# Expert weights fetched ahead of the token gathers, the second layer norm reduced to centring, and the shared blocks reordered

### What is the reference?

```python
def xattn(h, ids, C):                       # C: (4, 256, 256), used as Wg, Wu and Wd
    e = minimum(clip(ids, 0, 12499) // 3125, 3)
    y_e = (silu(h @ C[e].T) * (h @ C[e].T)) @ C[e].T
    return y_e                              # of the token's own expert e

def ffn(h):                                 # h: 1024 x 256
    s = sigmoid(h @ router_weight.T)        # 16 scores
    # 4 groups of 4 experts; keep 2 groups by the sum of their two best (s + bias); then top 2 experts
    w = s[top2] / (sum(s[top2]) + 1e-20)
    routed = sum_k w[k] * relu(h @ w_up[k])**2 @ w_down[k]      # 256 -> 128 -> 256
    return routed + relu(h @ shared_up)**2 @ shared_down        # 256 -> 512 -> 256

x = x + xattn(layernorm(x), ids, C)
x = x + ffn(layernorm(x))                   # layernorm: (x - mean) / sqrt(var + 1e-5)
```

### Which lines change?

GpSimd issues the loads of WU and WD before its eight gathers of x instead of behind them. The ring of attention weights is six deep instead of four, and the ring of routed weights now lies in the same memory. The first norm is done in groups of 1, 2, 3 and 2 tiles instead of 2, 3 and 3.

The second norm is no longer applied to the rows. GpSimd subtracts the mean alone, TensorE transposes and routes each centred tile inside the loop over attention pairs, and the factor 1/sqrt(var + eps) is multiplied into the logits, and its square into the shared output and the weights of the routed output (relu squared makes it a square). VectorE computes it for all eight tiles in one chain at the end. `invert_rows` comes ahead of the last shared block, and two instead of four shared output tiles come ahead of the routed pairs, six behind them. GpSimd's constants are made in another order, and the first steps wait for those that they read only.

```diff
-LN1_GROUPS = [(0, 2), (2, 5), (5, NT)]
-LN2_GROUPS = [(0, CT), (CT, NT)]
-NW1, NW2 = 4, 6
-SD_EARLY = 4
+LN1_GROUPS = [(0, 1), (1, 3), (3, 6), (6, NT)]
+NW1, NW2 = 6, 6
+SD_EARLY = 2
...
-        W2 = sb("W2", [P, NW2, KB * F2])
+        W2 = W1[:, 0:NW2 // 2, :].rearrange("p n (h w) -> p (n h) w", h=2)
...
-            for c, (t0, t1) in enumerate(LN2_GROUPS):
-                for t in range(t0, t1):
-                    sp.wait_ge(normed2[t], 1)
-                sp.dma_start(table_t[:, t0:t1, :], XN[:, t0:t1, :]).then_inc(table_out, 16)
+            for t in range(NT):
+                sp.wait_ge(centred, t + 1)
+                sp.dma_start(table_t[:, t, :], XN[:, t, :]).then_inc(table_out, 16)
...
+            pool.dma_start(WU[:].rearrange("p (e k f) -> p e k f", e=E2, k=KB),
+                           w_up.rearrange("e (k p) f -> p e k f", p=P)).then_inc(wu_in, 16)
+            pool.dma_start(WD[:].rearrange("p (e d) -> p e d", e=E2),
+                           w_down.rearrange("e p d -> p e d")).then_inc(wd_in, 16)
             pool.wait_ge(tokens_ready, 1)
             for t in range(NT):
                 pool.indirect_dma_start(
                     X[:, t * D:(t + 1) * D], None, x_rows,
                     bass.IndirectOffsetOnAxis(ap=token_of[:, t:t + 1], axis=0),
                     bounds_check=TOKENS - 1, oob_is_err=False).then_inc(x_in[t], 16)
-            pool.dma_start(WU[:].rearrange("p (e k f) -> p e k f", e=E2, k=KB),
-                           w_up.rearrange("e (k p) f -> p e k f", p=P)).then_inc(wu_in, 16)
-            pool.dma_start(WD[:].rearrange("p (e d) -> p e d", e=E2),
-                           w_down.rearrange("e p d -> p e d")).then_inc(wd_in, 16)
             pool.wait_ge(scaled1, len(LN1_GROUPS))
             for q in range(4):
                 pool.memset(Y[:, q * NR * D // 4:(q + 1) * NR * D // 4], 0.0).then_inc(y_zero, 1)
-
-            pool.wait_ge(table_out, 16 * len(LN2_GROUPS))
+            pool.wait_ge(xt_moved, NT)
+            for t in range(NT):
+                pool.wait_ge(mean_ready, t + 1)
+                pool.tensor_scalar(XN[:, t, :], X[:, t * D:(t + 1) * D], mv[:, t, 0:1], None, ALU.subtract
+                                   ).then_inc(centred, 1)
+
+            pool.wait_ge(table_out, 16 * NT)
...
@@ -368,6 +378,7 @@
                 last.then_inc(inverted1, 1)
 
             def transpose_w(e):
+                pe.wait_ge(consts, CONSTS)
                 pe.wait_ge(ctx_in[e // 2], 16)
                 for kb in range(KB):
...
             def transpose_x2(t):
-                pe.wait_ge(normed2[t], 1)
+                pe.wait_ge(centred, t + 1)
                 pe.wait_ge(xt_saved, NT + t - 1)
...
-            def route(c):
-                t0, t1 = LN2_GROUPS[c]
-                pe.wait_ge(rw_saved, 1)
...
+            def route(t):
+                if t == 0:
+                    pe.wait_ge(rw_saved, 1)
                     pe.wait_ge(pairs1_ready, 2)
-                for t in range(t0, t1):
-                    pe.wait_ge(xt_saved, NT + t + 1)
-                    for kb in range(KB):
-                        last = pe.matmul(LOGITS[:, t * E2:(t + 1) * E2], XT2[:, kb, t * P:(t + 1) * P], RT[:, kb, :],
-                                         start=(kb == 0), stop=(kb == KB - 1))
+                pe.wait_ge(xt_saved, NT + t + 1)
+                for kb in range(KB):
+                    last = pe.matmul(LOGITS[:, t * E2:(t + 1) * E2], XT2[:, kb, t * P:(t + 1) * P], RT[:, kb, :],
+                                     start=(kb == 0), stop=(kb == KB - 1))
                 last.then_inc(logits_ready, 1)
...
             pe.wait_ge(pairs1_ready, 1)
             e = pair_experts(mybir.EngineType.PE, e_reg1, 0, NP1, NT - 1, E1 - 1)
             transpose_x1(0)
+            hidden(0, e[0])
             transpose_x1(1)
-            hidden(0, e[0])
+            transpose_x1(2)
             hidden(1, e[1])
             project(0)
-            for t in range(*LN1_GROUPS[1]):
-                transpose_x1(t)
             hidden(2, e[2])
             project(1)
+            for t in range(*LN1_GROUPS[2]):
+                transpose_x1(t)
             hidden(3, e[3])
             project(2)
             hidden(4, e[4])
             project(3)
-            for t in range(*LN1_GROUPS[2]):
+            hidden(5, e[5])
+            project(4)
+            for t in range(*LN1_GROUPS[3]):
                 transpose_x1(t)
-            for n in range(5, NP1):
+            for n in range(6, NP1):
                 hidden(n, e[n])
                 project(n - 1)
+                transpose_x2(n - 6)
+                if n > 6:
+                    route(n - 7)
             project(NP1 - 1)
-            for t in range(*LN2_GROUPS[0]):
+            for t in range(5, NT):
                 transpose_x2(t)
-            route(0)
-            shared_up_block(0)
-            for t in range(*LN2_GROUPS[1]):
-                transpose_x2(t)
-            route(1)
-            for m in range(1, 5):
+                route(t - 1)
+            route(NT - 1)
+            for m in range(5):
                 shared_up_block(m)
             rank_rows()
-            for m in range(5, 2 * SB):
-                shared_up_block(m)
+            shared_up_block(5)
+            shared_up_block(6)
+            invert_rows()
+            shared_up_block(7)
             shared_down_tile(0)
-            invert_rows()
-            shared_down_tile(1)
             pe.wait_ge(wd_in, 16)
             pe.wait_ge(pairs2_ready, 1)
-            e = pair_experts(mybir.EngineType.PE, e_reg2, 0, NP2, NR - 1, E2 - 1)
-            for t in range(2, SD_EARLY):
-                shared_down_tile(t)
+            e = pair_experts(mybir.EngineType.PE, e_reg2, 0, 12, NR - 1, E2 - 1)
+            shared_down_tile(1)
+            e += pair_experts(mybir.EngineType.PE, e_reg2, 12, NP2, NR - 1, E2 - 1)
             transpose_slots(0)
             transpose_slots(1)
             for n in range(NP2 + 1):
@@ -581,10 +591,10 @@
...
-            def norm_start(t0, t1):
+            def norm_means(t0, t1):
                 settle()
                 for t in range(t0, t1):
                     then(V.bn_aggr(mv[:, t, :], stats[:, t, :]))
                 settle()
+
+            def norm_start(t0, t1):
                 cs = slice(t0, t1)
...
+            def norm_shift(t0, t1):
+                cs = slice(t0, t1)
+                V.scalar_tensor_tensor(out=shift[:, cs], in0=mv[:, cs, 0], scalar=-1.0, in1=rstd[:, cs], op0=ALU.mult,
+                                       op1=ALU.mult).then_inc(scaled1, 1)
+
+            def apply_norm(t):
                 V.tensor_scalar(XN[:, t, :], X[:, t * D:(t + 1) * D], mv[:, t, 0:1], rstd[:, t:t + 1], ALU.subtract,
-                                ALU.mult).then_inc(normed[t], 1)
+                                ALU.mult).then_inc(normed1[t], 1)
+
+            def centre(t):
+                settle()
+                V.bn_aggr(mv[:, t, :], stats[:, t, :]).then_inc(mean_ready, 1)
+
+            def scale_logits():
+                dve.wait_ge(logits_ready, NT)
+                V.tensor_tensor(scaled_logits[:], LOGITS.rearrange("p (t e) -> p t e", e=E2),
+                                rstd[:].unsqueeze(2).broadcast_to([P, NT, E2]), ALU.mult).then_inc(logits_scaled, 1)
+                then(V.tensor_tensor(rstd_squared[:], rstd[:], rstd[:], ALU.mult))
 
             def gate(n):
                 dve.wait_ge(h_free, n + 1)
@@ -813,12 +827,13 @@
             def add_shared(t):
                 use = y_use(t)
...
             def add_shared(t):
                 use = y_use(t)
                 dve.wait_ge(y_ready, use + 1)
-                V.tensor_tensor(X[:, t * D:(t + 1) * D], YB[use % 2][:, 0:D], X[:, t * D:(t + 1) * D], ALU.add
-                                ).then_inc(y_free, 1)
+                V.scalar_tensor_tensor(out=X[:, t * D:(t + 1) * D], in0=YB[use % 2][:, 0:D],
+                                       scalar=rstd_squared[:, t:t + 1], in1=X[:, t * D:(t + 1) * D],
+                                       op0=ALU.mult, op1=ALU.add).then_inc(y_free, 1)
...
-                then(V.tensor_tensor(weight[:], pv[:], psum_w[:].unsqueeze(1).broadcast_to([P, K2, NT]), ALU.mult))
+                link(V.tensor_tensor(weight[:], pv[:], psum_w[:].unsqueeze(1).broadcast_to([P, K2, NT]), ALU.mult))
+                then(V.tensor_tensor(weight[:], weight[:], rstd_squared[:].unsqueeze(1).broadcast_to([P, K2, NT]),
+                                     ALU.mult))
...
             for n in range(E1 - 1, NP1):
                 if n + 1 < NP1:
                     gate(n + 1)
-                if n == CT + E1 - 1:
-                    norm_start(*LN2_GROUPS[0])
-                if n == CT + E1:
-                    norm_guess(*LN2_GROUPS[0])
-                if n == CT + E1 + 1:
-                    norm_end(*LN2_GROUPS[0], scaled2)
-                    dve.wait_ge(scaled2, 1)
-                    for t in range(2, CT):
```

(155 more changed lines are left out.)

### What did one profiled run look like?

How to read it: one execution, slowest core, us unless ns; L and a number is a source line. 1 busy time by engine, 2 the same in 40 slices (tenths; PEclk the granted TensorE clock), 3 DMA queues, 4 the chain that set the end, 5 groups by cost and what they waited for, 6 DMA issues and landing times.

```text
span 149.8 us, 2417 instructions
## 1 busy us (share of the span) xinstructions
PE 104.7 (70%) x579; PEld 81.1 (54%) x579; DVE 84.0 (56%) x297; ACT 47.5 (32%) x121; POOL 58.1 (39%) x83
## 2 busy tenths in 40 slices
PE   0660198839999599999952999999999999400000
PEld 0550184736897377454642778898888868200000
DVE  0852976523377980888387116666778752238600
ACT  3230138344333445775600035556222200000000
POOL 7047790071000000000047777700077777407760
PEclk9999999987999999999997589999999999955555
DMA  3868549999430044000006737744356322289320
GB/s 87 278 212 287 195 89 281 293 353 360 167 139 1 2 147 140 0 0 0 0 20 189 211 112 193 217 156 146 138 202 231 134 98 95 86 249 352 117 98 24
DMA packets 13804, 22.85 MB, mean 153 GB/s; under 512 B 2000, under 2 KB 8544, under 8 KB 13792
## 3 DMA queue, kind: packets, MB, share of 16 engines
q1 hardware_dynamic: 10432, 12.22, 24.1%
q0 software_dynamic: 3360, 10.49, 22.8%
HBM read 11.56 MB, written 4.19 MB: 105 GB/s over the span
## 4 chain that ended last, share of the span: by engine, by line
PE 52%; DVE 14%; DMA 12%; POOL 7%; issue 7%; ACT 2%; POOLq 1%; SPq 1%; DVEq 0%; ACTq 0%
PE Y L514 10%; PE H L506 9%; PE H L458 9%; PE H L422 6%; PE Y L469 6%; DMA W<-WT 5%; PE T L388 5%; PE Y L433 4%; POOL routed L344 3%; DMA XS<-routed 3%; DMA X<-in_x,token_of 2%; PE M L447 2%; POOL out L349 2%; DVE X L990 2%; DMA routed<-Y,dest 2%
## 5 line engine op out<-in xcount | busy, mean ns | idle before, releaser
L338 POOL DMA_INDIRECT XS<-table,source x16 | 16.1, 1005 | 46.7 <-DVE source L892 42.1
L344 POOL DMA_INDIRECT routed<-Y,dest x16 | 15.8, 987 | 16.2 <-DVE Y L906 12.9
L469 PE MATMUL Y<-sd,GS 128*128 128x256 f32 x64 | 17.5, 436 | 4.3 <-DVE X L816 4.3
L514 PE MATMUL Y<-WD,AT 128*128 (+1 forms) x62 | 19.5, 396 | 0.4 <-DVE AT L899 0.3
L506 PE MATMUL H<-XST,W 128*128 (+1 forms) x124 | 19.4, 279 | 0.3 <-issue 0.3
L469 PEld LDWEIGHTS Y<-sd,GS 128*128 128x128 f32 x64 | 13.9, 222 | 7.7 <-issue 5.5
L506 PEld LDWEIGHTS H<-XST,W 128*128 128x128 f32 x124 | 16.5, 191 | 2.8 <-issue 1.5
L906 DVE SCALAR_TENSOR_TENSOR Y<-Y,mask 128x256 f32 (+1 forms) x31 | 15.0, 484 | 5.0 <-PE Y L514 2.2
L422 PE MATMUL H<-XT,W 128*128 (+1 forms) x88 | 14.1, 315 | 3.0 <-DMA W<-WT 2.8
L422 PEld LDWEIGHTS H<-XT,W 128*128 128x128 f32 x88 | 13.1, 224 | 4.9 <-issue 4.7
L458 PE MATMUL H<-XT,su 128*128 128x512 f32 x32 | 14.5, 600 | 0.0
(11 more groups left out here) (146 smaller groups left out, 144.5 us busy)
## 6 DMA issues: line engine op xcount, KB each, us to landing
W<-WU SPq DMA_DIRECT2D x31, 128.0 KB
W<-WT SPq DMA_DIRECT2D x11, 256.0 KB, 3.6
WU<-in_L_ffn_w_up POOLq DMA_DIRECT2D x1, 2048.0 KB, 11.8
WD<-in_L_ffn_w_down POOLq DMA_DIRECT2D x1, 2048.0 KB, 18.2
XS<-routed SPq DMA_DIRECT2D x8, 256.0 KB, 4.6
ctx_raw<-in_ctx SPq DMA_DIRECT2D x2, 512.0 KB, 4.2
table<-XN SPq DMA_DIRECT2D x2, 512.0 KB, 3.1
su<-in_L_ffn_shared_up SPq DMA_DIRECT2D x1, 512.0 KB, 6.3
```

Source lines behind the costliest of these rows:

```text
L338: pool.indirect_dma_start(XS[:, r, :], None, table, bass.IndirectOffsetOnAxis(ap=source[:, r:r + 1], axis=0), bounds_check=TOKENS - 1, oob ...
L344: pool.indirect_dma_start(routed, bass.IndirectOffsetOnAxis(ap=dest[:, r:r + 1], axis=0), Y[:, r * D:(r + 1) * D], None, bounds_check=ROWS ...
L469: last = pe.matmul(YB[use % 2][:, 0:D], GS[:, c * SB + ib, j * P:(j + 1) * P], sd[:, ib, :], start=(ib == 0), stop=(ib == SB - 1))
L514: pe.matmul(YB[use % 2][:, 0:D], AT[:, n % 2, :], WD[:, bass.ds(e * D, D)], start=True, stop=True).then_inc(y_ready, 1)
```

### How fast was the old version?

| what | before |
|---|---|
| median of 3 runs | 153.43 us (151.6 to 179.34) |
| the profiled execution's own time | 151.54 us |
| its span in the trace | 149.8 us |
| TensorE busy | 104.7 us (70%) |
| VectorE busy | 84.0 us (56%) |
| ScalarE busy | 47.5 us (32%) |
| GpSimd busy | 58.1 us (39%) |
| granted TensorE clock, mean | 0.904 |
| granted clock, 75 to 88 us | 0.74 |
| mean DMA share and rate, 24 to 32 us | 1.03, 309 GB/s |

### What happened to the run time?

Run time went up by 6.7%.

The new kernel takes 164.35 us (median of 4 runs, 161.68 to 165.27) where the kernel before takes 152.82 us (median of 4). The ratio is 1.067, with a 95% interval of 1.045 to 1.089: slower. The ratio is formed from the faster executions of each kernel (161.68 and 163.67 us of the new one, which puts the loss at about 10 us), while the profiled execution of the new kernel took 165.04 us, so the 13.5 us between its span of 163.3 us and the 149.8 us before are some 3 us more than the change costs.

A forecast was written before the change was run, and what follows sets the result against it. Two stretches decide: TensorE's wait for x and expert weights, and the stretch before the routed pairs. About 152.5 minus 2 minus 4.5 gives 146 us, stated as 146.5; range 142.5 to 152.

The forecast's parts named there:

- The landing of x: Front of the kernel: x tile 0 lands at 20 to 27 us, behind WU and WD, and the first pair runs at 26.
- a delay of 6.7 us: Front: the first attention pair runs at 26 us instead of 19.3, 6.7 us later than before.
- The mechanism: Front: WU and WD are issued first, at about 4 us, and the gathers of x stand behind them in the same queue.
- 20 us for the 4 MB alone: Front: WU and WD, served one behind the other, need about 20 us of the queues.
- 8.2 us for a wait: Attention pairs: the 8.2 us stall for the fifth pair's weights goes, with nothing big left to compete and a deeper ring.
- The removal of the second norm's chain ahead of the router: Between last attention pair and router: the chain goes, its transposes move into the pair loop, about 1.8 us gained.
- the short wait: Start of the attention pairs: the new first group adds a short wait, about 1.5 us lost by guess.
- The stretch before the routed pairs: Second stretch: earlier inversion gives about 2 us, one shared tile instead of two saves 3.5; 5.5 us, row gathers may take one.
- The row that was taken for tile 0: Front of the kernel before: tile 0 of x was read as landed at about 14.2 us, the first pairs running at 19.3.
- its strongest rival: Loads share the queues evenly, x lands at 29 us or later, time 154 to 156 us; chance of slower 0.13.

### Why was the prediction wrong?

The main cause: GpSimd's gathers of x were served behind the 4 MB that GpSimd had issued just before them, and all of the kernel stands behind x. Tile 0 of x was taken up at 30.20 us instead of 12.19, and the first attention pair ran 15.2 us later. With nothing but the two loads put back behind the gathers the kernel took 146.31 us instead of 164.35, and the old kernel with nothing but the move took 162.33 us instead of 153.13.

**The landing of x, forecast at 20 to 27 us with the first pair at 26, was the step that failed first.** Tile 0 landed at 30.2 us and the first pair ran at 34.55, so a delay of 6.7 us in the sum came out as 15.2. The mechanism was named rightly: with the 4 MB issued by ScalarE instead, tile 0 landed 7.8 us after its issue rather than 22.0, under the same load. The size was not. The forecast counted 20 us for the 4 MB alone. Before x can land, all that shares the DMA engines with the weights has to move too: 1 MB of attention weights, 1 MB of shared weights, and six copies of 256 KB, issued by SyncE, beside the 4.2 MB. That makes about 7.9 MB, and the engines moved 292 GB/s over the first 30 us, or 8.8 MB, some of it x. The forecast took a landing between the case in which GpSimd's queue goes first and the one in which the queues share. The trace shows the second: WD landed at about 29.95 us and x at 30.18. The Trainium skill, on the page "DMA: Bandwidth & Descriptors", section "Queues, rings and completion order", says that each engine consumes one ring's descriptors in order and goes round robin between the rings that have work. The trace agrees with the first half, in that the gather landed just behind the WD of its own queue. It fits the second: WD took 23.8 us beside the copies that SyncE had asked for, where it had taken 18.2 before.

There is a slip besides. In the kernel before, 5.1 us passed from the landing at 14.23 us to the first pair at 19.30. From a landing in the middle of 20 to 27 us that leads to about 28.6, and not to 26.

**The sum credited 8.2 us for a wait that cost TensorE 2.8.** The prediction read it from the chain, where the load of the fifth pair's weights stands as one piece of 8.16 us from 23.81 on. TensorE's own timeline in the kernel before shows that it worked on pairs three and four until 29.46 us of that:

```profile
28.43 1.03 PE L433 MATMUL Y<-W,G 128*128 128x256 f32 x4
32.29 1.98 PE L422 MATMUL H<-XT,W 128*128 x8 [2.83 <-DMA W<-WT]
34.06 1.91 PE L433 MATMUL Y<-W,G 128*128 128x256 f32 x4
37.17 1.15 PE L422 MATMUL H<-XT,W 128*128 x8
```

The pair behind the wait also ran slowly, at a granted clock of 0.57 from 32 to 36 us: its two pieces took 1.98 and 1.91 us, where those of other pairs took 1.15 and 1.03. In all, the move alone, in the old kernel, made the stretch of attention pairs shorter by 3.5 us. Moreover, the wait was gone without the move: in the new kernel with the gathers first, TensorE had no wait for attention weights. The ring of six is the likely reason, but it was not tried by itself. So even the gain that was meant to pay for the later x did not need it.

**The removal of the second norm's chain ahead of the router, forecast to gain 1.8 us, gained behind the pairs and lost more among them.** The fair measure is the old kernel with the move alone, in which the wait for weights is gone too. From the end of the last attention projection to the choice of experts it took 9.5 us, the new kernel 4.9. But the attention pairs themselves took 28.1 us there and 34.1 in the new kernel (34.55 to 68.68). About 2.3 of these 6 us lie between the first pair and the second, which waits for tile 1: the short wait that the forecast had expected of the new first group. Another 2.5 are the transposes and the routing that now run between pairs. From the first pair to the choice this is a loss of 1.5 us; against the kernel before, with its wait for weights, it is a gain of 2.0 (39.0 us instead of 41.0), where the forecast had 8.2 plus 1.8 less 1.5.

**The stretch before the routed pairs came out as forecast, but its gain was in part only moved.** From the choice to the first routed pair took 23.1 us instead of 28.3: 5.2 us against 5.5 forecast. The inversion ran right behind its last input, and one shared tile instead of two stood behind the pairing. It would have been more, but the matmuls that rank the rows now queue behind five shared blocks in one piece of 10.14 us, and VectorE waited 3.3 us for them.

From the first routed pair to the last addition took 38.1 us instead of 33.3, so 4.8 of the 5.2 us were given back. Before, the two shared tiles behind the pairing had taken up two costs. VectorE loaded its registers for 3.46 us from 82.0 us on, while TensorE worked on these tiles. And it was they that ran at a low granted clock, 0.57 from 81 to 88 us, after TensorE had waited 4.28 us; the routed pairs then ran at 1.00 (88 to 98 us). Now VectorE loads its registers for 2.74 us right after the first pair has started, and TensorE waits 2.06 us for its product. The pairs behind it run at a granted clock of 0.50 (100 to 106 us), at 2.13 us from one to the next, where later ones take 1.10. By these rows the wait makes 2.1 us and the slow pairs about 3, which is an estimate that no run isolates. With the gathers first the same stretch took 37.4 us (78.06 to 115.50), so most of this belongs to the rearrangement and not to the move.

TensorE's timeline in the kernel before (start us, us, and in brackets its idle time before):

```profile
81.29 6.53 PE L469 MATMUL Y<-sd,GS 128*128 128x256 f32 x16 [4.28 <-DVE X L816]
```

And in the new kernel:

```profile
100.12 1.22 PE L521 MATMUL Y<-WD,AT 128*128 128x256 f32 x2 [2.06 <-DVE AT L916]
103.70 1.06 PE L513 MATMUL H<-XST,W 128*128 x4
108.23 0.61 PE L513 MATMUL H<-XST,W 128*128 x4
```

**The row that was taken for tile 0 was tile 1.** The chain's gather issued at 10.70 us is the second one; tile 0 had been taken up at 12.19 us. With a group of its own for tile 0 and the gathers first, the first pair ran at 15.66 us instead of 19.30; 0.9 of that comes from the gather, issued at 8.35 us instead of 9.21. But the second pair's piece ended at 22.15 us instead of 22.69, so most of the start won is lost again in the wait for tile 1.

The forecast named as its strongest rival the one that happened, x landing at 29 us or later, but its time of 154 to 156 us was built on the same credits. With the terms as measured (15.2 - 2.0 - 5.2 + 4.8 + 0.7) the span is 13.5 us longer than that of the kernel before.

### What carries over to other kernels?

Loads that are needed late must not be issued ahead of small ones that start the work in the same queue, even if the queue would be idle: 2 MB in front cost 9 us of the whole time here (one execution), 4 MB 16 to 18. To say when the last transfer of a full queue lands, while the other queues are busy too, add up all bytes that every queue has asked for by then and divide by the rate that the profile shows for full engines. And a DMA piece in the chain of work is not idle time: read the idle time of the engine that waited, here 2.83 us of a piece of 8.16. Last, work taken off the path may have hidden something: here two shared tiles had covered a register load and borne the low clock, and with one tile left in their place the routed pairs paid for both.

### What was not expected of the hardware?

- The queue that held the large loads mattered for a small transfer's own time: tile 0 of x landed 7.8 us after its issue with the 4 MB in ScalarE's queue and 22.0 us with them in GpSimd's own. The Trainium skill, on the page "DMA: Bandwidth & Descriptors", section "Issuing engines are not separate DMA queues", says that starting transfers on several engines saves only the sequencer's time. For the sum of the bytes that holds here (311 and 319 GB/s); for one small transfer it does not, and the measurement decides.
- ScalarE issued the first 2 MB in 0.88 us, but the second held it for 11.37 us; GpSimd issued the same two in 1.86 and 1.22 us. Why is not settled by these runs.
- The granted clock of an idle TensorE was recorded differently in two traces: 1.00 from 10 to 30 us in the new kernel's, and 0.63 and then 0.50 in that of the old kernel with the move. This need not be a trait of the kernels: the mean clocks of the new kernel's four executions were 0.93, 0.85, 0.93 and 0.84, and those of the other 0.86, 0.92, 0.91 and 0.94. Since one trace of each is kept, it stays open whether the idle stretch makes that difference. The first pairs after it were slow in both: 2.06 us for eight matmuls in the new kernel, at a recorded clock of 1.00, where later pairs took 1.15, and 3.77 for sixteen in the other.
